# One edge tile of 54 by single-row DMAs, and one-hot products with node rows in three bf16 parts

## The diff under test

- In layer one, every run takes a third tile out of GpSimd's gathers, and in layer two the runs before iteration 40 take out one. Its 128 rows come by 128 DMAs of one row each, 72 issued by SyncE and 56 by ScalarE, in portions between their other work, each with the source number loaded in a register. They land in a block buffer of their own, `gat_run`.
- The first run of either layer (iterations 1 to 3) stays plain: 27 runs pick or leave out in layer one, where 28 did, and 12 in layer two. In iterations 1 to 3 of layer one, node rows are split in three bf16 parts (ScalarE copies, VectorE subtracts) and stored to `x_parts`.
- The picked tiles take three bf16 products per node tile with these parts instead of one fp32 product.
- The radial parts of layer two are loaded by one DMA of 90 rows (each of the three parts three times) instead of three DMAs of 30, 20 and 10 rows, with nine rows of `fc1` parts instead of six.
- SyncE's order in layer one is changed, and VectorE splits the radial inputs in the last two blocks of an iteration instead of blocks 1 to 4.
- Layer two's loops take three iterations at a time.

```diff
+BY_SP, BY_ACT = range(2)
+ROWS = (72, 56)
+EARLY_RUNS = (EARLY - 1) // RUN - 1
+LEFT_OUT = ((K, K), (1, 0))
+
+
+def slots(*counts):
+
+    at, lo = {}, 0
+    for n, point, rows in counts:
+        at[n, point] = (lo, rows)
+        lo += rows
+    return at
+
+
+SLOTS = (
+    (slots((0, 0, 16), (0, 1, 8), (1, 0, 16), (1, 1, 16), (2, 0, 16)),
+     slots((0, 0, 4), (0, 3, 8), (0, 5, 8), (1, 0, 8), (1, 3, 8), (1, 5, 8), (2, 0, 8), (2, 1, 4))),
+    (slots((0, 0, 8), (0, 2, 8), (0, 4, 8), (1, 0, 8), (1, 2, 12), (1, 4, 12), (2, 0, 8), (2, 2, 8)),
+     slots(*((n, q, 8) for n in range(RUN) for q in (0, 2, 4) if (n, q) < (2, 2)))),
+)
+assert all(sum(n for _, n in SLOTS[layer][by].values()) == ROWS[by] for layer in range(2) for by in (BY_SP, BY_ACT))
...
-        rad = [carve(BE // 2, 6 * NB).bitcast(BF16) for _ in range(U)]
-
-        pick_rows = [work[:, shared0 + 480 + 480 * n:shared0 + 960 + 480 * n].rearrange("p (r d) -> p r d", d=D) for n in range(3)]
-        pick_hot = [work[:, prod0 + 768 * n:prod0 + 768 * n + 768].rearrange("p (r e) -> p r e", r=3) for n in range(2)]
-        pick_diag = work[:, prod0 + 1536:prod0 + 1792].rearrange("p (k e) -> p k e", k=PICKED)
+        rad = [carve(BE // 2, 9 * NB).bitcast(BF16) for _ in range(U)]
+        gat_run = by_edge_tile(D)
+        used[0] = -(-used[0] // 8) * 8
+        row_idx = [carve(n, 1).bitcast(I32) for n in ROWS]
...
+        pick_rows = [parts_at(shared0 + 480), parts_at(shared0 + 1200), parts_at(prod0 + 1024)]
+        pick_hot = [work[:, prod0 + 384 * n:prod0 + 384 * n + 384].bitcast(BF16).rearrange("p (r e) -> p r e", r=3) for n in range(2)]
+        pick_diag = work[:, prod0 + 768:prod0 + 1024].rearrange("p (k e) -> p k e", k=PICKED)
...
+        split_x = [banks[5 + n][:, 0:3 * D].rearrange("p (r d) -> p r d", d=D) for n in range(2)]
+        split_rest = banks[4][:, 0:3 * D].rearrange("p (r d) -> p r d", d=D)
...
         rad_dram = dram("rad_dram", [BLOCKS, 3, NB, BE], BF16)
+        x_parts = dram("x_parts", [NPAD, 3, D], BF16)
...
-            body(0, True, False, None, None)
+            for i in range(1 if run == 1 else 1 + RUN):
+                body(i, i == 0, False, None, None)
+            if run > 1:
+                runs -= 1
             with engine.Fori(0, runs) as b:
-                chunks(b, b * run + 1, None)
+                chunks(b, b * run + (EARLY - runs * run), None, True)
...
+        def gat_of(pick, q):
+
+            return gat_run if picking(pick, q) else gat[q]
...
+        def preparing(i, q):
+
+            return (i - 1) * U + q if isinstance(i, int) and 1 <= i <= RUN else None
...
+        def row_numbers(engine, by, layer, i, pick):
+
+            if layer == 1 and not pick[2]:
+                return
+            lo = (0, ROWS[BY_SP])[by]
+            engine.dma_start(row_idx[by], a["src"][bass.ds(i * 2 + PICK_HALF, 1), lo:lo + ROWS[by], H - 1:H].rearrange("o p t -> o (p t)"),
+                             allow_slow_non_contiguous=True)\
+                  .then_inc(row_idx_loaded[layer][by], 16)
+
+        def fetch_rows(engine, by, layer, i, pick, point, table, freed):
+
+            lo, n = SLOTS[layer][by].get((pick[0], point), (0, 0)) if pick is not None and (layer == 0 or pick[2]) else (0, 0)
+            if n and lo == 0:
+                wait_apart(engine, row_idx_loaded[layer][by], pick[1] * 16 + 16)
+                wait_apart(engine, freed, i * U)
+            if n:
+                _, rows = nc.values_load_multi_w_load_instructions(
+                    row_idx[by][0:1, lo:lo + n], engines=[(SP, ACTIVATION)[by]], min_val=0, max_val=N - 1,
+                    skip_runtime_bounds_check_because="an edge's source is a node")
+                for e, row in enumerate(rows, (0, ROWS[BY_SP])[by] + lo):
+                    engine.dma_start(gat_run[e:e + 1, K - 1, :], table[bass.ds(row, 1), :]).then_inc(rows_landed[layer][by], 16)
+
+        def wait_rows(engine, layer, pick):
+
+            for by in (BY_SP, BY_ACT) if layer == 0 or pick[2] else ():
+                wait_apart(engine, rows_landed[layer][by], pick[1] * (16 * ROWS[by]) + 16 * ROWS[by])
+
+        def gather_block(pool, i, q, first, table, loaded, landed, freed, pick, tiles=range(K)):
             h = q // 3
             if q % 3 == 0:
                 wait_apart(pool, loaded[h], i * 16 + 16)
             if not first:
 
                 wait_apart(pool, freed, i * U + (q + 1 - U))
-            for k in range(skipped, K):
+            for k in tiles:
                 t = q % 3 * K + k
-                pool.indirect_dma_start(gat[q][:, k, :], None, table, bass.IndirectOffsetOnAxis(idx[h][:, t:t + 1], 0)).then_inc(landed[q], 16)
+                pool.indirect_dma_start(gat_of(pick, q)[:, k, :], None, table, bass.IndirectOffsetOnAxis(idx[h][:, t:t + 1], 0)).then_inc(landed[q], 16)
...
-            for lo, n in ((0, 3), (3, 2), (5, 1)):
-                sp.dma_start(dst[lo * NB:(lo + n) * NB, :], rad_dram[bass.ds(c, 1), 0:n].rearrange("o m b e -> (o m b) e"))\
-                  .then_inc(semaphore, 16)
+            sp.dma_start(dst,
+                         rad_dram[bass.ds(c, 1), :].rearrange("o m b e -> o (m b) e").to_broadcast([3, 3 * NB, BE])).then_inc(semaphore, 16)
...
-        RUNS = (ITERS - 1) // RUN
+        RUNS = (ITERS - 1) // RUN - 1
...
                     if pick is not None and pick[0] == 0:
                         sp.dma_start(pick_idx, a["src"][bass.ds(i * 2 + PICK_HALF, 1)].rearrange("o p t -> (o p) t")[:, 2 * K:2 * K + PICKED])\
                           .then_inc(pick_idx_loaded, 16)
+                        sp.wait_ge(split_stored[3], 16 * len(GROUPS[3::4]))
+                        row_numbers(sp, BY_SP, 0, i, pick)
                     if not last:
-                        refill_indices(sp, i, 0, idx_loaded[0], gathered[0], pick)
+                        refill_indices(sp, 0, i, 0, pick)
+                    if tile is not None:
+                        nodes0.load(sp, tile, a["x"])
+                    if not first:
+                        radial_out(i - 1)
+                        radial_in(i)
+                    if not last:
+                        fetch_rows(sp, BY_SP, 0, i, pick, 0, a["x"], summed[0])
                     else:
                         sp.wait_ge(pick_done, PICK_CREDIT + RUNS * len(GROUPS))
                         for n, t in enumerate(LAST):
@@ -776,20 +864,19 @@
                     if first:
                         sp.dma_start(rel[:, SOON:].bitcast(I32), a["dst_tiles"][:, SOON:]).then_inc(rel_rest_loaded, 16)
                         sp.dma_start(sh[:, SOON:], a["sh"][:, SOON:]).then_inc(sh_rest_loaded, 16)
-                    if tile is not None:
-                        if not early(tile, 1):
-                            nodes0.store(sp, tile - 1)
-                        nodes0.load(sp, tile, a["x"])
                     if not last:
-                        refill_indices(sp, i, 1, idx_loaded[0], gathered[0], pick)
-                    radial_out(i)
+                        refill_indices(sp, 0, i, 1, pick)
+                    if tile is not None and not early(tile, 1):
+                        nodes0.store(sp, tile - 1)
                     if not last:
-                        radial_in(i + 1)
+                        fetch_rows(sp, BY_SP, 0, i, pick, 1, a["x"], summed[0])
+                    else:
+                        radial_out(i)
                     if last and tile is not None:
                         nodes0.store(sp, tile)
                 def ending():
...
+                    if pick is not None and pick[0] == 0:
+                        row_numbers(sp, BY_SP, 1, i, pick)
                     for q in blocks(last):
 
                         if not (first and q < 3) and not (last and q >= LASTQ - 3):
                             sp.wait_ge(hid_lin_done, i * U + (q - 2))
                             load_radial(sp, rad[(q + 3) % U], i * U + (q + 3), rad_loaded[(q + 3) % U])
                         if q % 3 == 2 and not last:
-                            refill_indices(sp, i, q // 3, idx_loaded[1], gathered[1], ())
+                            refill_indices(sp, 1, i, q // 3, pick)
                         if q == 2 and tile is not None:
                             if not early(tile, 1):
                                 nodes1.store(sp, tile - 1)
                             nodes1.load(sp, tile, pre_dram)
+                        fetch_rows(sp, BY_SP, 1, i, pick, q, y_dram, z_ready)
...
-                def gather_all(table, loaded, landed, freed):
+                def gather_all(layer, table, freed):
+                    loaded, landed = idx_loaded[layer], gathered[layer]
                     for q in range(U):
-                        if table is y_dram and q == 3:
+                        if layer == 1 and q == 3:
                             nodes0.all_stored(pool, NT)
-                        gather_block(pool, 0, q, True, table, loaded, landed, freed)
```

(186 more changed lines are left out.)

15 lines of the change are left out of this document (5 added, 10 removed).

## The program it belongs to

```python
# layer one
ss, vv = (s[src], v[src])
e0 = sh[:, 0:1]
e1 = sh[:, 1:4]
dot = jnp.einsum('eui,ei->eu', vv, e1)
out0 = C0 * (ss * e0 @ W1 + dot * INV3 @ W2)
p3 = (ss @ W3)[:, :, None] * e1[:, None, :] * INV3
p4 = jnp.einsum('eui,uw->ewi', vv * e0[:, :, None], W4) * INV3
p5 = jnp.einsum('eui,uw->ewi', jnp.cross(vv, e1[:, None, :]), W5) * INV6
out1 = C1 * (p3 + p4 + p5)
m_agg = jax.ops.segment_sum(m, dst, num_segments=n)
...
# layer two
h = jax.nn.relu(edge_length_embedded @ W_fc1 * (1.0 / np.sqrt(N_BASIS))) * RELU_GAIN
w = h @ W_fc2 * (1.0 / np.sqrt(N_RADIAL))
y0 = l0[edge_src]
y1 = l1[edge_src]
m0 = w0 * y0 * e0
m1 = (w1 * y0)[:, :, None] * e1[:, None, :]
m2 = (w2 * e0)[:, :, None] * y1
m3 = w3 * jnp.einsum('eud,ed->eu', y1, e1) * INV_SQRT3
s0 = jax.ops.segment_sum(m0, edge_dst, num_segments=N) * inv
...
# around them
x = _layernorm(x + layer_one(x), axis=-1)
x = _layernorm(x + layer_two(x), axis=-1)
```

## Baseline

| | |
|---|---|
| median of 3 runs | 3899.14 us (3889.41 to 3901.19) |
| profiled execution | 3887.15 us, span 3885.3 us, granted TensorE clock 0.98 |
| PE / PEld busy | 3593.0 us (92%) / 3180.9 us (82%) |
| DVE busy | 2433.5 us (63%) |
| ACT busy | 509.8 us (13%) |
| POOL busy | 2912.2 us (75%) |
| DMA queues, share of 16 engines | gathers 26.6%, ScalarE's 10.6%, SyncE's 7.7% |

### Its profile

The page is one execution under the profiler, slowest core; times in us unless marked ns, Lnnn a source line. Parts: engine busy times, 40 slices in busy tenths (PEclk is TensorE's granted clock), DMA queues, the critical chain, the costliest instruction groups (busy, mean ns, idle before and its releaser), DMA issues.

```text
span 3885.3 us, 121831 instructions
## 1 busy us (share of the span) xinstructions
PE 3593.0 (92%) x41545; PEld 3180.9 (82%) x41545; DVE 2433.5 (63%) x6163; ACT 509.8 (13%) x1191; POOL 2912.2 (75%) x3079
## 2 busy tenths in 40 slices
PE   7888889899999999999799999999999999999998
PEld 6888778888888888888687777777788888888887
DVE  6656556556666666666465566655566666666665
ACT  2000000001111111111111111111122221222122
POOL 7777777777777777777677777777777777777776
PEclk9999999999999999999899999999999999999999
DMA  6555555555555555555333333333333333333333
GB/s 169 141 136 141 136 140 140 140 137 150 151 149 152 147 149 148 153 147 149 86 78 78 79 78 78 79 78 78 79 84 87 85 85 87 85 85 85 86 85 75
DMA packets 508924, 436.28 MB, mean 112 GB/s; under 512 B 163464, under 2 KB 459378, under 8 KB 508626
## 3 DMA queue, kind: packets, MB, share of 16 engines
q0 software_dynamic: 147360, 251.69, 26.6%
q10 hardware_dynamic: 185546, 112.77, 10.6%
q1 hardware_dynamic: 175935, 70.68, 7.7%
HBM read 410.72 MB, written 24.06 MB: 112 GB/s over the span
## 4 chain that ended last, share of the span: by engine, by line
POOL 40%; issue 25%; PE 22%; DMA 7%; SPq 2%; DVE 2%; ACTq 1%; DVEq 1%; POOLq 1%; ACT 1%
POOL work L268 40%; PE psum_all L1075 10%; PE psum_all L323 5%; PE psum_all L327 4%; DMA work<-in_x,idx 3%; PE psum_all L457 2%; DMA work<-y_dram,idx 1%; DMA work<-in_src 1%; SPq L760 1%; DMA idx<-in_src 1%; DVEq L192 1%; DMA work<-in_x 1%; DVE work L282 0%; PE psum_all L476 0%; ACT work L416 0%
## 5 line engine op out<-in xcount | busy, mean ns | idle before, releaser
L268 POOL DMA_INDIRECT work<-y_dram,idx x1563 | 1482.7, 949 | 495.1 <-issue 445.0
L268 POOL DMA_INDIRECT work<-in_x,idx x1507 | 1428.5, 948 | 459.5 <-issue 431.6
L323 PE MATMUL psum_all<-work 128*128 128x128 f32 x6252 | 939.8, 287 | 224.0 <-DVE work L313 98.1
L323 PEld LDWEIGHTS psum_all<-work 128*128 128x128 f32 x6252 | 807.4, 194 | 380.0 <-DVE work L313 167.5
L1075 PE MATMUL psum_all<-work 128*128 128x160 f32 x5488 | 872.6, 309 | 0.2
L1075 PEld LDWEIGHTS psum_all<-work 128*128 128x128 f32 x5488 | 774.3, 192 | 19.7 <-issue 2.9
L309 DVE TENSOR_TENSOR work<-psum_all,work 128x384 f32<-128x384 f32 x521 | 290.7, 558 | 639.0 <-DMA work<-y_dram,idx 635.2
L1148 PE MATMUL psum_all<-fc,work 100*128 100x192 f32 x3126 | 650.5, 345 | 0.0
L1148 PEld LDWEIGHTS psum_all<-fc,work 100*128 100x128 f32 x3126 | 496.2, 190 | 90.9 <-issue 90.9
L1301 DVE TENSOR_TENSOR work<-work,psum_all 128x768 f32<-128x768 f32 (+1 forms) x476 | 437.5, 919 | 164.5 <-PE psum_all L1075 152.3
L1008 ACT ACTIVATE work<-psum_all 100x384 f32<-100x384 f32 x521 | 255.1, 490 | 1322.3 <-PE psum_all L1125 1302.4
(11 more groups left out here) (107 smaller groups left out, 1365.9 us busy)
## 6 DMA issues: line engine op xcount, KB each, us to landing
work<-in_x ACTq DMA_DIRECT2D x448, 240.0 KB
work<-y_dram,idx POOLq DMA_INDIRECT x1563
work<-in_x,idx POOLq DMA_INDIRECT x1507
rad_dram<-work SPq DMA_DIRECT2D x261, 45.0 KB
work<-rad_dram SPq DMA_DIRECT2D x521, 22.5 KB
work<-rad_dram SPq DMA_DIRECT2D x521, 15.0 KB
work<-rad_dram SPq DMA_DIRECT2D x521, 7.5 KB
work<-in_radial SPq DMA_DIRECT2D x87, 90.0 KB
```

The lines of the kernel that those rows point to most:

```text
L268: pool.indirect_dma_start(gat[q][:, k, :], None, table, bass.IndirectOffsetOnAxis(idx[h][:, t:t + 1], 0)).then_inc(landed[q], 16)
L323: pe.matmul(bank[0].rearrange("p (j n) -> p j n", j=4), rows[:, k, 0:P], hots[:, k, 1:5, :], start=(k == 0), stop=(k == K - 1))
```

## A guess before measuring

GpSimd's indirect gathers were taken to bound both layers; 37 fewer at 1.253 us take 46.4 us off 3899.1 us, giving 3852.7 us, with the additions beside the path. Forecast 3852 us, 3836 to 3880 us in 8 cases of 10.

## Timing with the edit

Slower: a run takes 6.7% more time than it did.

The changed kernel takes 4158.45 us (median; 4155.41 to 4171.5) against 3900.16 us before: ratio 1.0672, 95% interval 1.0656 to 1.0688. It is slower. The profiled execution has a span of 4154.7 us, against 3885.3 us.

A forecast was written before the change was run, and what follows sets the result against it.

The forecast's parts named there:

- GpSimd's gathers bound the kernel: Both layers: GpSimd's indirect gathers stand one behind the other over almost the whole span, with little else on the path.
- 37 fewer gathers at 1.253 us each, 46.4 us: GpSimd: 25 fewer gathers in layer one and 12 in layer two, 1.253 us each with gaps, save 46.4 us.
- What is added lies beside the path if it fits: Per run of 51 gathers, 63.9 us: SyncE's 72 row DMAs take 30 us, ScalarE's 56 take 23 us, off the path.
- The five blocks of lead: Layer one: GpSimd has five blocks of lead before it must wait; DMA engines are a little over half busy.
- The named way to the other side: SyncE in layer one: row DMAs over 0.9 us each, late index refills, 27 runs of some 75 us, about 4150 us; slower 0.09.
- Three bf16 products cost TensorE no longer than the fp32 one: Picked tiles on TensorE: three bf16 products should take no longer than the one fp32 product they replace.

## Review

### Why the prediction was wrong

**The main cause.** The forecast was 3852 us, a gain of 46 us; measured was 4158 us, a loss of 258 us. The cause is ScalarE's 56 single-row DMAs a run (three iterations) in the part of layer one that also normalises node tiles. The change put 16 of these DMAs, 0.4 us each, between ScalarE's last work on one node tile and its copy of sums for the next, in two iterations of three, and 4 in the third; TensorE stood some 5 us for the copy behind 16 and 2.3 us behind 4. It stood 198.3 us in all, in 46 places (9.7 us before), was granted 0.50 of its clock right after such a wait, and summed blocks later; GpSimd, which has six block buffers and may refill one only when its block is summed, stood for TensorE 261 us beyond its ordinary gaps. With ScalarE's rows left out of that part alone, the kernel took 3883.3 us. With the same rows issued in other places it took 3949.9 us and TensorE's wait for the copy fell to 10.9 us. With SyncE's 72 rows a run left out instead, it took 4150.3 us.

**GpSimd's gathers bound the kernel: right for the kernel before, wrong for the kernel after.** From 0 to 800 us of the changed kernel it still held: 639 gathers, one each 1.25 us, and 6.4 us of gaps put down to TensorE from 100 to 800 us. From 820 to 2080 us the bound was the chain from ScalarE's copy over TensorE's sums to GpSimd's free buffers.

**37 fewer gathers at 1.253 us each, 46.4 us: the count and the price were right, the gain was buried.** Gathers with their gaps went from 1888.0 to 2139.0 us in layer one: 31.3 us less for 25 gathers, 282 us more of waits. In layer two they went from 1977.8 to 1991.9 us: 15.0 us less for 12 gathers, 29 us more, nearly all of it (1551 x 18 ns = 28 us) in longer gathers. Even without the main cause the gain was not there: with ScalarE's late rows left out, 3883.3 us is 0.6% under the 3905.2 us of the kernel before measured beside it, 22 us and not 46, and that kernel leaves out work. In its trace the gathers of layer one took 1879.5 us with their gaps, where 25 fewer alone would make 1856.7 us, and those of layer two 1979.6 us, where 12 fewer would make 1962.8 us.

**"What is added lies beside the path if it fits": the step that failed.** The prediction priced ScalarE's 56 DMAs at 23 us in a run of 64 us and compared the sum with the run. The price was right: eight took 3.2 to 3.6 us. The test was wrong: the overlap that it assumed was not there, and 275 us went with it. ScalarE was busy 13% of the span (issuing DMAs isn't counted as busy), but it isn't free in between: TensorE, VectorE and ScalarE pass each node tile back and forth (copy, square root, transposed copy, output copy, clear) while TensorE sums blocks of some 3 us, and a delay in this exchange is a delay of TensorE. A portion of 8 DMAs is as long as such a block. The five blocks of lead that GpSimd has, named as the reserve, don't take up 2.3 to 5 us in every 21 us iteration. For that TensorE would have to catch up in between, and it has little room: with ScalarE's late rows left out it was still busy 861 of the 980 us from 820 to 1800 us, which leaves, as an estimate, some 2.5 us in 21 us.

**The named way to the other side gave the right number for a wrong reason.** The prediction said that SyncE would be overrun if a row DMA cost over 0.9 us, and put 4150 us on it; that this came within 9 us of the measured time is luck. SyncE's sixteen rows took 6.5 to 6.9 us, 0.4 us each, and GpSimd's waits for indices were 16.3 us in the changed kernel, 15.7 us before. The engine that came late was ScalarE, of which the prediction had only the sum of its DMAs.

**Three bf16 products cost TensorE no longer than the fp32 one: right.** The fp32 products took 872.6 us for 2744 of them (each recorded twice, 5488 times), 318 ns each; the bf16 ones 678.1 us for 7938, 85 ns each or 256 ns for three, part of them at the lower clock.

**The clock and the turn of the loop are not the cause.** The granted clock was 0.85 from 820 to 2080 us (0.99 before, from 820 to 1850 us), and TensorE stood some 5 us at the turn of its loop. Without ScalarE's late rows the clock was 0.92 from 820 to 1800 us and the turns were as long, and GpSimd's waits for TensorE were ordinary gaps. The rest of the clock's fall came with the waits and makes the loss larger: the node tiles' products took 135.6 us instead of 84.4 us. The Trainium skill, page "TensorE: Matmul & The Clock Gate", section "What's actually happening", has the lower of two levels, 1.2 GHz, as the default that activity releases; the trace agrees, with 1.00 granted while TensorE was busy and 0.50, 1.2 GHz, after its 4.75 us wait.

**What stays open.** The 18 ns that layer two's gathers grew: 969 ns with the old radial loads, 962 ns with the old loops and no rows there, and between 958 and 967 ns in five kernels with the same layer two, so a part of it is no more than the difference between traces. And 54 to 67 us, against the kernel without ScalarE's late rows, that two other placings of the rows did not win back; the traces put it on waits for late rows, for node-row loads and for ScalarE's copy, but no run removed them all and kept the rows.

### What to carry to other kernels

An engine at 13% busy may still have no room: ask which engine waits for its next instruction, and how long after the one before. At 0.4 us each, 8 DMA issues are over 3 us in which the engine does nothing else; keep them off an engine that answers to others in every block, or out of the place where another engine waits for it. Here leaving out 56 row DMAs a run on ScalarE gave back 275 us, and issuing them elsewhere 208 us; leaving out SyncE's 72 gave back 8 us, measured while ScalarE's were still in the way.

### What the runs showed of the hardware

- A DMA of one 640-byte row holds the issuing engine's queue about 0.4 us with its register load, about the 0.36 us that SyncE's load of indices, 128 rows of 36 bytes, takes. The Trainium skill, page "DMA: Bandwidth & Descriptors", section "Issuing engines are not separate DMA queues", calls the time to start a DMA "usually small relative to the DMA itself"; here one issue is 0.4 us, but 56 of them on one queue are 23 us in a run of 64 us, and their place decided the time.
- TensorE stood about 5 us at most turns of its loop, in the group "issue": 44.2 us in 8 places from 100 to 800 us. The kernel before had 19.7 us in 20 places there, 11.6 us of it at two turns (5.96 and 5.63 us); its other turns show no wait over 3 us. The body of its loop has 98 more recorded products (294 instead of 196), and the instruction loads of queue q8 in the profile's page grew from 0.92 to 4.57 MB (4.26 MB with layer two's loops as before). That the code is fetched anew at each turn fits this, but no run tested it.
- After a wait of 4.75 us the clock granted to TensorE was 0.50, and ten fp32 products took 3.03 instead of 1.63 us.
